# Five of 32 one-hot groups on ScalarE in three tiles of four, and gate groups ahead of up products

## Chip, core, metric

One of the eight cores of a Trainium2 chip runs the kernel. The metric is device time in microseconds (us) of one execution. TensorE (PE in the profile) multiplies matrices, VectorE (DVE), ScalarE (ACT) and GpSimd (POOL) work elementwise, SyncE (SP) issues DMAs. Each engine runs its own list of instructions in order and waits on semaphores that others raise.

## What is computed

Eight sequences of 1024 tokens of 128 channels go through a product-key expert layer, a mixer with running sums, and the same expert layer again. The expert layer, for four heads and 128 keys a side:

```python
sx, ix = top_k(sim[0], 8); sy, iy = top_k(sim[1], 8)
scores, pos = top_k(sx[..., :, None] + sy[..., None, :], 8)      # of 64 pairs
indices = take(ix * 128 + iy, pos)                               # of 2048 experts
ew = einsum('btd,bthkd->bthk', h, down_embed[indices])
ew = silu(ew) * softmax(scores)
experts = einsum('bthk,bthkd->btd', ew, up_embed[indices])
out = silu(h @ w_gate.T) * (h @ w_up.T) @ w_down.T + experts
```

The layer's input is normalised, its output is halved and added to x. The mixer: q, k, v from x; running sums of exp(k) and exp(k) v; their ratio times sigmoid(q); a gated product; a projection.

## The kernel before

**Blocks and passes.** Tokens are cut into 16 blocks of 512 (4 tiles of 128). Each block goes through the expert layer twice, which makes 32 *passes*: `schedule` writes `body(n, ...)` of each engine for n = -2 to 31, by hand, in one fixed order. `body(n)` works at the experts of pass n, at the choice of experts of pass n + 1 (similarities of tiles 2 and 3, ranking), at the first similarities of pass n + 2 (tiles 0 and 1, after turning its x), and at the stages 0 to 3 of mixers: `mixed(n, j)` is the block whose mixer is at stage j. Up to pass 17 the mixers start in every odd pass, so even passes hold the stages 1 and 3 and odd ones 0 and 2; in passes 20 to 24 all four stages of four mixers stand in each pass (*full* passes); after 27 there are none.

**The experts without a gather.** All 2048 experts are evaluated. `experts_down(n, t)` (L491 to L493, three f16 matmuls per 128 experts) gives h times `down_embed` for tile t in four banks; ScalarE's `take_down` (L610) applies Silu into `sg[t % 2]`. The index of an expert is 128 a + b. VectorE's `one_hot(n, t)` (L1095) compares `iota_b` with the b of each slot for 32 groups of 128 slots into `hot_b[:, t % 2]`, one instruction of 4096 columns. A small product of one-hot a and softmax weight (`vw`, by VectorE) is spread by DMA into `vbd`. `gates(n, t)` on TensorE (L515, 64 matmuls in two halves) multiplies the two to the weight of each expert for each token, in `gate`; VectorE's `weigh(n, t, h)` (L1105) multiplies half h into `sg`; `experts_up(n, t)` (L526, 16 f32 matmuls which the trace shows as 32, then L530) multiplies by `up_embed` into `acc`.

**Waits.** `gates(n, t)` waits for `one_hot(n, t)` and, by half, for `weigh` of the tile before; `experts_up(n, t)` waits for both halves of `weigh(n, t)`. The products into `stream` use three banks in turn (`stream_uses`, a list of the uses in TensorE's order; `empty` waits until the use three before has been taken out by ScalarE or VectorE), so a fourth group of `experts_down` waits for the Silu of the first. VectorE's `halve` (L1019) stands behind the wait for `sims(n+2, 0)`. ScalarE's `take_sims(n+1, 3)` (L602, L604) waits for `where_y(n+1, 1)` (L960) on VectorE, which reads the buffer last; then come `statistics(n+2)` (L654 to L661), in passes with a mixer at stage 0 also `mix_statistics` (L668 to L676), and `take_down(n, 2)`. L694 (`take_z`) takes the flip of z; L736 (`take_sum`) waits for the running sums; L626 to L630 (`store_twice`) double the turned coordinates, on which VectorE's L1064 waits. L1116 is `divisor`, L1137 `mix_residual`; both free a bank.

Of the kernel before, what the change touches and what calls it, by code (L numbers as in the profile page):

```python
# [26 lines left out]
P = 128  # L27
TPB = 4
# [15 lines left out]
def emit(nc, x, w_qkv_t, w_swiglu_t, w_out_t, w_queries, keys_t, down_t, up, w_gu_t, w_down_t, out):  # L44
# [5 lines left out]
    with ExitStack() as ctx:  # L50
# [50 lines left out]
        half = sb("half", [P, 2 * TPB * H * K, K // 2], F16)  # L101
        picked = sb("picked", [P, 2, TPB * H, K])
        wkv = sb("wkv", [P, 2, 2, TPB, P])
        ab = sb("ab", [P, 2, TPB * SL], F16)
        wexp = sb("wexp", [P, TPB * H, K])
        wsum = sb("wsum", [P, TPB * H])
        ab_t = sb("ab_t", [P, 2, TPB * GR], F16)
        a_2 = sb("a_2", [P, TPB * GR, 2], F16)
        b_2 = sb("b_2", [P, 2, TPB * GR, 2], F16)
        w_t = sb("w_t", [P, TPB * GR])  # L110
# [280 lines left out]
        def _(pe):  # L391
# [112 lines left out]
            def gates(n, t):  # L504

                if t < 2:
                    pe.wait_ge(vbd_in if t else vbd0_in, 64 * (n + 1))
                pe.wait_ge(hot_d, 4 * n + t + 1)
                for h in range(2):
                    wait(pe, sg_d, 8 * n + 2 * t + h - 1)  # L510
                    for i in range(16):
                        g = 16 * h + i
                        o = gate[:, h, i // 8, (i % 8) * 64:(i % 8 + 1) * 64]
                        for part in range(2):
                            mm = pe.matmul(o, hot_b[:, t % 2, g, :],  # L515
                                           vbd[:, t, :, g, part, :],
                                           start=(part == 0), stop=(part == 1))
                    mm.then_inc(g_mm, 1)
# [14 lines left out]
            def body(n, cur, nxt, second, odd):  # L533

                for m in mixed(n, 3):
                    turn_y(m)
                if nxt:
                    sims(n + 1, 2, 1 - odd)
                if cur:
                    experts_down(n, 1, odd)  # L540
                for m in mixed(n, 3):
                    gate_and_up(m)
                if cur:
                    gates(n, 0)
                if nxt:
                    sims(n + 1, 3, 1 - odd)

                if cur:
                    gates(n, 1)
                    experts_up(n, 0, odd)  # L550
                    experts_down(n, 2, odd)
                    experts_up(n, 1, odd)
                for m in mixed(n, 3):
                    turn_h(m)

                if cur:
                    gates(n, 2)
                    experts_down(n, 3, odd)
                if second and n > -2:
                    turn(n + 2)  # L560
                if cur:
                    experts_up(n, 2, odd)
                for m in mixed(n, 3):
                    mix_out(m)
                for m in mixed(n, 2):
                    running_sums(m)

                if cur:
                    gates(n, 3)
                for m in mixed(n, 0):  # L570
                    turn_z(m)
                if second:
                    sims(n + 2, 0, odd)
                if n == -1:
                    pe.wait_ge(wsplit, 2)
                    pe.wait_ge(w_late, 16 * 5)
                if nxt:
                    experts_down(n + 1, 0, 1 - odd)
                    mlp_up(n + 1, 1 - odd)
                if second:  # L580
# [14 lines left out]
        def _(act):  # L595
# [27 lines left out]

            def store_twice(m, odd):
                act.wait_ge(tail_d, at(m, "a_t"))
                act.copy(a_2[:], ab_t[:, 0, :, None].broadcast_to(twice)).then_inc(twice_d, 1)  # L626
                act.wait_ge(tail_d, at(m, "w_t"))
                act.copy(w_2[:, 0], w_t[:, :, None].broadcast_to(twice)).then_inc(twice_d, 1)
                act.wait_ge(tail_d, at(m, "b_t"))
                act.copy(b_2[:, odd], ab_t[:, 1, :, None].broadcast_to(twice)).then_inc(twice_d, 1)  # L630

            def take_turned(m, odd):
                act.wait_ge(xt_d, m + 1)
# [120 lines left out]
            def body(n, cur, nxt, second, odd):  # L754
                if n == -1:
                    act.wait_ge(w_early, 32)
                    act.copy(down[:, 0, :], down_stage).then_inc(whi, 1)
                    act.copy(wgu[:, 0, :], gu_stage).then_inc(whi, 1)

                for m in mixed(n, 3):  # L760
                    take_y(m)
                if nxt:
                    take_sims(n + 1, 2)
                if cur:
                    take_down(n, 1)
                for m in mixed(n, 3):
                    take_gate(m)
                if second and n > -2:
                    rows_there(n + 2)
                if nxt:  # L770
                    take_sims(n + 1, 3)
                if second and n > -2:
                    statistics(n + 2)
                for m in mixed(n, 0):
                    mix_statistics(m)

                if cur:
# [12 lines left out]

                if nxt:
                    act.wait_ge(tail_d, at(n + 1, "shifted"))
                    act.activation(wexp[:], wexp[:], ACT.Exp).then_inc(exp_d, 1)
                    for m in mixed(n, 1):
                        exponentials(m)
                    act.activation(table_one[:], ones[:, 0:1], ACT.Silu)
                for m in mixed(n, 0):
                    take_z(m)
                if second:
                    take_sims(n + 2, 0)  # L800
                if nxt:
                    take_down(n + 1, 0)
                    take_mlp(n + 1, 1 - odd)
                if second:
                    take_sims(n + 2, 1)
                for m in mixed(n, 0):
                    take_qkv(m)
                if nxt:
                    store_twice(n + 1, 1 - odd)
                for m in mixed(n, 0):  # L810
                    mean_squares(m)

# [116 lines left out]
        def _(dve):  # L929
# [107 lines left out]
            def coordinates(n):  # L1037

                flat = "p m k -> p (m k)"
                dve.wait_ge(tail_d, at(n, "wsum"))  # L1040
                dve.reciprocal(wsum[:], wsum[:]).then_inc(tail_d, 1)
                dve.wait_ge(tail_d, at(n, "picked"))
                dve.tensor_scalar(ab[:, 0, :], picked[:, 0].rearrange(flat), float(NA - 1), None, ALU.min).then_inc(tail_d, 1)
# [6 lines left out]
                dve.tensor_tensor(ab[:, 1, :], bclamp, picked[:, 1].rearrange(flat), ALU.max).then_inc(tail_d, 1)  # L1050

            def to_slots(n):

                dve.wait_ge(tail_d, at(n, "a"))
                dve.transpose(ab_t[:, 0, :], ab[:, 0, :]).then_inc(tail_d, 1)
# [3 lines left out]
                dve.transpose(ab_t[:, 1, :], ab[:, 1, :]).then_inc(tail_d, 1)  # L1059

            def first_hot(n):

# [27 lines left out]
            def one_hot(n, t, odd):  # L1090

                wait(dve, g_mm, 8 * n + 2 * t - 2)
                if t == 0:
                    dve.wait_ge(twice_d, 3 * n + 3)
                dve.tensor_tensor(by_pair(hot_b[:, t % 2]), by_pair(iota_b[:, None, :].broadcast_to([P, GR, P])),  # L1095
                                  b_2[:, odd, t * GR:(t + 1) * GR, None, :].broadcast_to([P, GR, P // 2, 2]),
                                  ALU.is_equal).then_inc(hot_d, 1)

            def weigh(n, t, h):
# [213 lines left out]
```

## Time and profile before

| | |
|---|---|
| median of 3 runs | 1746.75 us (1743.89 to 1748.92) |
| profiled execution, its own time | 1749.66 us |
| its span, first to last instruction | 1747.7 us |
| PE, PEld (weight loads), DVE, ACT, POOL busy | 1584.2, 1418.0, 1578.3, 1038.6, 364.9 us |
| mean granted clock of TensorE | 0.979 of full speed |

A row of the timeline is start, duration, engine, line, operation, output<-inputs, shape and count; in brackets the engine's idle time before it and what ended it. Matmuls are pipelined: a row's end lies 0.16 us behind the moment at which the next matmul may start, so a bubble is the bracket's figure plus 0.16.

### The profile page before, as it was taken

Reading aid. Unit: us, or ns where it says so; the run is one execution under the profiler, and the core shown is the slowest. Engines: PE = TensorE matmul, PEld = TensorE weight load, DVE = VectorE, ACT = ScalarE, POOL = GpSimd, SP = SyncE. Lnnn points to the kernel's source line nnn. Section 1 sums busy time; section 2 is a strip of 40 time slices with the busy share of each in tenths; the row PEclk is TensorE's granted clock in tenths of the full one; section 3 lists DMA queues with packets and bytes.
Section 4 is the critical chain, followed back from the end, with each engine's and each line's share of the span. In section 5 each row is a group of like instructions: output and inputs, shape, how many; then the busy total and the mean of one; then the engine's idle time right before and its main releaser. Section 6 shows DMA issues by size and latency. Waiting matters only on the chain.

```text
span 1747.7 us, 54514 instructions
## 1 busy us (share of the span) xinstructions
PE 1584.2 (91%) x21680; PEld 1418.0 (81%) x21680; DVE 1578.3 (90%) x6045; ACT 1038.6 (59%) x2820; POOL 364.9 (21%) x303
## 2 busy tenths in 40 slices
PE   3889999899999989899898998998989899899997
PEld 1778888897888888788797887887878798788887
DVE  5999999899998989989999988887888899999995
ACT  4556666565757646666665666666567655455441
POOL 3112211222021222202222112312330232011100
PEclk8999999999999999999999999999999999999999
DMA  5111110011110111111011110110111011110011
GB/s 168 26 26 26 27 26 12 16 26 26 26 32 3 25 32 26 32 26 26 8 26 32 26 32 2 26 32 1 26 32 26 2 32 32 32 26 19 22 32 38
DMA packets 34094, 48.59 MB, mean 28 GB/s; under 512 B 4528, under 2 KB 14896, under 8 KB 33712
## 3 DMA queue, kind: packets, MB, share of 16 engines
q1 hardware_dynamic: 33840, 45.11, 11.2%
q8 instruction: 171, 2.80, 0.7%
q14 instruction: 83, 0.68, 0.1%
HBM read 7.34 MB, written 4.19 MB: 7 GB/s over the span
## 4 chain that ended last, share of the span: by engine, by line
PE 45%; DVE 35%; ACT 10%; issue 6%; DMA 2%; SPq 1%; POOL 0%; ACTq 0%; DVEq 0%; POOLq 0%
PE acc L526 16%; DVE sg L1105 7%; PE gate L515 6%; DVE hot_b L1095 5%; DVE idx_y L960 4%; PE stream L491 3%; PE stream L429 2%; PE stream L492 2%; PE stream L493 2%; DVE idx_x L956 2%; DVE pos L986 2%; PE acc L530 2%; DVE vw L1076 2%; PE stream L442 2%; ACT unused L658 2%
## 5 line engine op out<-in xcount | busy, mean ns | idle before, releaser
L526 PE MATMUL acc<-upw,sg 128*128 128x128 f32 x4096 | 501.4, 282 | 24.2 <-DVE sg L1105 24.2
L526 PEld LDWEIGHTS acc<-upw,sg 128*128 128x128 f32 x4096 | 484.4, 197 | 33.7 <-DVE sg L1105 31.6
L610 ACT ACTIVATE sg<-stream 128x512 f32<-128x512 f32 x512 | 301.3, 596 | 198.5 <-PE stream L493 175.5
L1105 DVE TENSOR_TENSOR sg<-sg,gate 128x1024 f32<-128x1024 f32 x256 | 305.8, 1211 | 112.0 <-PE gate L515 112.0
L491 PE MATMUL stream<-xs,down 128*128 128x128 f16 x2048 | 356.3, 221 | 54.2 <-ACT sg L610 33.9
L493 PE MATMUL stream<-xs,down 128*128 128x128 f16 x2048 | 356.1, 221 | 0.0
L492 PE MATMUL stream<-xs,down 128*128 128x128 f16 x2048 | 356.1, 221 | 0.0
L515 PEld LDWEIGHTS gate<-vbd,hot_b 128*128 128x128 f16 x8192 | 260.1, 99 | 53.4 <-DMA vbd<-vw 45.6
L515 PE MATMUL gate<-vbd,hot_b 128*128 128x64 f16 x8192 | 268.4, 194 | 37.4 <-DMA vbd<-vw 23.6
L1095 DVE TENSOR_TENSOR hot_b<-iota_b,b 128x4096 f16<-128x4096 f16 x128 | 289.7, 2284 | 0.0
L491 PEld LDWEIGHTS stream<-xs,down 128*128 128x128 f16 x2048 | 202.2, 99 | 71.9 <-ACT sg L610 36.6
L906 POOL TENSOR_TENSOR act_g<-act_g,act_u 128x1024 f32<-128x1024 f32 x32 | 75.6, 2361 | 847.2 <-DVE hot_b L1095 847.2
L492 PEld LDWEIGHTS stream<-xs,down 128*128 128x128 f16 x2048 | 202.3, 99 | 5.2 <-issue 0.3
L493 PEld LDWEIGHTS stream<-xs,down 128*128 128x128 f16 x2048 | 202.5, 99 | 0.0
L602 ACT COPY cand_x<-stream 128x64 f32<-128x64 f32 x128 | 27.2, 212 | 290.4 <-DVE idx_y L960 218.0
L604 ACT COPY sim<-stream 128x512 f32<-128x512 f32 x256 | 138.8, 597 | 1.7 <-PE stream L481 1.7
L960 DVE FIND_INDEX8 idx_y<-top_y,sim 128x8 uint16<-128x128 f32 x512 | 137.1, 284 | 0.0
L942 DVE MAX8 cand_x<-sim 128x8 f32<-128x128 f32 x512 | 110.6, 278 | 8.2 <-issue 8.2
L479 PE MATMUL stream<-keyw,xs 128*128 128x512 f16 x256 | 99.0, 387 | 15.2 <-DVE y L1116 6.1
L947 DVE MAX8 top_y<-sim 128x8 f32<-128x128 f32 x512 | 109.7, 276 | 0.0
L480 PE MATMUL stream<-keyw,xs 128*128 128x512 f16 x256 | 98.7, 385 | 0.0
L481 PE MATMUL stream<-keyw,xs 128*128 128x512 f16 x256 | 98.5, 385 | 0.0
(145 smaller groups left out, 2707.6 us busy)
## 6 DMA issues: line engine op xcount, KB each, us to landing
vbd<-vw SPq DMA_DIRECT2D x128, 192.0 KB, 3.8
vbd<-vw SPq DMA_DIRECT2D x128, 64.0 KB, 2.0
out<-x_all SPq DMA_DIRECT2D x16, 256.0 KB, 3.5
sg<-down_t SPq DMA_DIRECT2D x1, 1024.0 KB, 8.3
x_all<-x SPq DMA_DIRECT2D x1, 512.0 KB, 4.6
sg<-w_gu_t SPq DMA_DIRECT2D x1, 256.0 KB, 6.3
w_qkv<-w_qkv_t SPq DMA_DIRECT2D x1, 192.0 KB, 2.8
sg<-w_queries SPq DMA_DIRECT2D x1, 128.0 KB, 4.0
```

What stands on the lines that cost most here:

```text
L491: pe.matmul(o, down[:, 0, e], xs[:, odd, 0, tok], start=True, stop=False)
L492: pe.matmul(o, down[:, 0, e], xs[:, odd, 1, tok], start=False, stop=False)
L493: mm = pe.matmul(o, down[:, 1, e], xs[:, odd, 0, tok], start=False, stop=True)
L515: mm = pe.matmul(o, hot_b[:, t % 2, g, :], vbd[:, t, :, g, part, :], start=(part == 0), stop=(part == 1))
L526: pe.matmul(acc[:, t, :], sg[:, t % 2, a, :], upw[:, a, :], start=(a == 0), stop=False)
L604: act.copy(sim[:, t % 2, j * 512:(j + 1) * 512], keys).then_inc(sim_out, 1)
L610: act.activation(sg[:, t % 2, 4 * j:4 * j + 4, :].rearrange("p a t -> p (a t)"), bank(f"down {t}", m, j), ACT.Silu).then_inc(dn_out, 1)
L942: dve.max(cand_x[:, t * H + h, NA:], keys_x(t)[h]).then_inc(top_d, 1)
L947: dve.max(top_y[:, t * H + h, :], keys_y(t)[h]).then_inc(top_d, 1)
L960: dve.max_index(idx_y[:, t * H + h, :], top_y[:, t * H + h, :], keys_y(t)[h]).then_inc(top_d, 1)
L1095: dve.tensor_tensor(by_pair(hot_b[:, t % 2]), by_pair(iota_b[:, None, :].broadcast_to([P, GR, P])), b_2[:, odd, t * GR:(t + 1) * GR, None, ...
L1105: dve.tensor_tensor(s, s, g, ALU.mult).then_inc(sg_d, 1)
```

## The change

Three things are changed. (1) In tiles 1, 2 and 3 of each pass VectorE's one-hot makes 27 of the 32 groups; ScalarE's new `one_hot(n, t)` makes groups 27 to 31: for each group |b - iota| (Abs, with the slot's b as bias) into `apart`, then one Relu of 1 - |b - iota| over 640 columns into `hot_b`. `gates` waits for both. For this b is kept in f32 (`b_id`, `b_t`). (2) On TensorE gates 2 stands ahead of `experts_up(1)`, gates 3 ahead of `experts_up(2)`, the mixer's output product and running sums; `experts_up(1)` stands behind `turn_h` and gates 2. (3) On ScalarE `mix_statistics` moves behind `take_down(n, 2)`, `take_sum` behind the exponentials, `store_twice` ahead of `take_qkv`.

```diff
 @@ tensor: gates
                 pe.wait_ge(hot_d, 4 * n + t + 1)
+                if t:
+                    pe.wait_ge(hot_s, 3 * n + t)
 @@ tensor: body
                     gates(n, 1)
                     experts_up(n, 0, odd)
                     experts_down(n, 2, odd)
-                    experts_up(n, 1, odd)
                 for m in mixed(n, 3):
                     turn_h(m)
                 if cur:
                     gates(n, 2)
+                    experts_up(n, 1, odd)
                     experts_down(n, 3, odd)
                 if second and n > -2:
                     turn(n + 2)
-                if cur:
-                    experts_up(n, 2, odd)
+                if cur:
+                    gates(n, 3)
                 for m in mixed(n, 3):
                     mix_out(m)
                 for m in mixed(n, 2):
                     running_sums(m)
-                if cur:
-                    gates(n, 3)
+                if cur:
+                    experts_up(n, 2, odd)
 @@ scalar
+            def one_hot(m, t):
+                act.wait_ge(tail_d, at(m, "b_t"))
+                wait(act, hot_s, 3 * m + t - 1)
+                for g in range(GV, GR):
+                    act.activation(apart[:, g - GV, :], iota_b[:], ACT.Abs, scale=-1.0,
+                                   bias=b_t[:, t * GR + g:t * GR + g + 1]).then_inc(apart_d, 1)
+                act.wait_ge(apart_d, (GR - GV) * (3 * m + t))
+                wait(act, g_mm, 8 * m + 2 * t - 2)
+                act.activation(hot_b[:, t % 2, GV:, :].rearrange("p g b -> p (g b)"),
+                               apart[:].rearrange("p g b -> p (g b)"), ACT.Relu, scale=-1.0, bias=1.0).then_inc(hot_s, 1)
 @@ scalar: body
                     take_down(n, 1)
+                    one_hot(n, 1)
...
                     statistics(n + 2)
-                for m in mixed(n, 0):
-                    mix_statistics(m)
+                    one_hot(n, 2)
                     take_down(n, 2)
                 for m in mixed(n, 3):
                     take_h(m)
+                for m in mixed(n, 0):
+                    mix_statistics(m)
                 if cur:
                     take_down(n, 3)
+                    one_hot(n, 3)
...
-                for m in mixed(n, 2):
-                    take_sum(m)
...
                     act.activation(table_one[:], ones[:, 0:1], ACT.Silu)
+                for m in mixed(n, 2):
+                    take_sum(m)
...
+                if nxt:
+                    store_twice(n + 1, 1 - odd)
                 for m in mixed(n, 0):
                     take_qkv(m)
-                if nxt:
-                    store_twice(n + 1, 1 - odd)
 @@ vector
+                wait(dve, apart_d, 3 * (GR - GV) * n)
+                dve.transpose(b_t[:], b_id[:]).then_inc(tail_d, 1)
...
+                groups = GV if t else GR
+                dve.tensor_tensor(by_pair(hot_b[:, t % 2, 0:groups]),
```

TensorE in an even pass, from the turn of x behind `experts_down(n, 3)` to the first similarities of pass n + 2. Before:

```order
L493 MATMUL stream<-xs,down 128x128
L405 MATMUL stream<-ident,xn 128x128 x4
L526 MATMUL acc<-upw,sg 128x128 x16
L530 MATMUL acc<-wdn,act_g 128x128 x2
L470 MATMUL stream<-w_o,flipped 128x128 x4
L515 MATMUL gate<-vbd,hot_b 128x64 x64
L479 MATMUL stream<-keyw,xs 128x512
```

Now:

```order
L499 MATMUL stream<-xs,down 128x128
L411 MATMUL stream<-ident,xn 128x128 x4
L523 MATMUL gate<-vbd,hot_b 128x64 x64
L476 MATMUL stream<-w_o,flipped 128x128 x4
L534 MATMUL acc<-upw,sg 128x128 x16
L538 MATMUL acc<-wdn,act_g 128x128 x2
L485 MATMUL stream<-keyw,xs 128x512
```

The gate group (L515, now L523) stood behind `experts_up(2)` and the mixer's output product and stands ahead of both.

ScalarE in an even pass, from `statistics(n+2)` to the copies of the turned x. Before:

```order
L654 ACTIVATE scaled,centre<-x_all 128x128 x4
L658 ACTIVATE unused,spread_2<-scaled,centre 128x128 x4
L661 ACTIVATE veps<-spread_2 128x4
L610 ACTIVATE sg<-stream 128x512 x4
L752 COPY flipped<-stream 128x512
L610 ACTIVATE sg<-stream 128x512 x4
L634 CAST xs<-stream 128x512
L636 COPY x_t<-stream 128x512
```

Now:

```order
L673 ACTIVATE scaled,centre<-x_all 128x128 x4
L677 ACTIVATE unused,spread_2<-scaled,centre 128x128 x4
L680 ACTIVATE veps<-spread_2 128x4
L644 ACTIVATE apart<-iota_b,b_t 128x128 x5
L648 ACTIVATE hot_b<-apart 128x640
L618 ACTIVATE sg<-stream 128x512 x4
L771 COPY flipped<-stream 128x512
L618 ACTIVATE sg<-stream 128x512 x4
L644 ACTIVATE apart<-iota_b,b_t 128x128 x5
L648 ACTIVATE hot_b<-apart 128x640
L653 CAST xs<-stream 128x512
L655 COPY x_t<-stream 128x512
```

A one-hot (L644 and L648) stands ahead of the first Silu group (`take_down(n, 2)`), and another between the second (`take_down(n, 3)`) and the turned x.

ScalarE in a full pass, from the mixer's scaling of x to the flip of z. Before:

```order
L687 ACTIVATE x_all<-x_all,shift_12,gain_x 128x128 x4
L736 COPY sum_kv<-stream 128x512
L793 ACT_TABLE_LOAD
L793 ACTIVATE wexp<-wexp 128x128
L726 ACTIVATE wkv<-wkv,rqk 128x128 x4
L729 ACTIVATE q_exp<-q_exp,rqk 128x128 x4
L731 ACTIVATE q_exp<-q_exp 128x512
L796 ACT_TABLE_LOAD
L796 ACTIVATE table_one<-ones 128x1
L694 COPY flipped<-stream 128x512
```

Now:

```order
L706 ACTIVATE x_all<-x_all,shift_12,gain_x 128x128 x4
L813 ACT_TABLE_LOAD
L813 ACTIVATE wexp<-wexp 128x128
L745 ACTIVATE wkv<-wkv,rqk 128x128 x4
L748 ACTIVATE q_exp<-q_exp,rqk 128x128 x4
L750 ACTIVATE q_exp<-q_exp 128x512
L816 ACT_TABLE_LOAD
L816 ACTIVATE table_one<-ones 128x1
L755 COPY sum_kv<-stream 128x512
L713 COPY flipped<-stream 128x512
```

The copy of the running sums (L736, now L755) moved from ahead of the exponentials and their table loads to behind them.

## Rows read from the trace of the kernel before

**Rows 1.** Waits, whole span: us in total, times, longest us.
```profile
DVE sg L1105 <- PE gate L515: 112.0, 48, 8.4
...
PE stream L491 <- ACT sg L610: 33.9, 16, 2.3
...
DVE pick L1064 <- ACT a L626: 27.1, 17, 4.2
...
PE acc L526 <- DVE sg L1105: 24.2, 32, 1.6
...
PE stream L491 <- ACT flipped L694: 14.5, 7, 2.8
```

**Rows 2.** Groups of instructions: busy us, mean ns | idle us before.
```profile
L1095 DVE TENSOR_TENSOR hot_b<-iota_b,b 128x4096 f16<-128x4096 f16 x128 | 289.7, 2284 | 0.0
...
L683 ACT ACTIVATE scaled<-x_all,shift,r 128x128 f32<-128x128 f32 x64 | 26.5, 499 | 0.0
...
L726 ACT ACTIVATE wkv<-wkv,rqk 128x128 f32<-128x128 f32 x64 | 20.2, 386 | 0.0
...
L634 ACT CAST xs<-stream 128x512 f16<-128x512 f32 x32 | 18.6, 580 | 8.3 <-PE stream L405 8.3
...
L757 ACT CAST down<-sg 128x2048 f16<-128x2048 f32 x1 | 1.9, 1902 | 0.0
```

**Rows 3.** Timeline of pass 8, ScalarE and TensorE, pieces.
```profile
479.94 0.60 ACT L610 ACTIVATE sg<-stream 128x512 f32<-128x512 f32 x1
...
488.99 2.55 ACT L610 ACTIVATE sg<-stream 128x512 f32<-128x512 f32 x4 [2.01 <-PE stream L493]
491.44 0.58 ACT L634 CAST xs<-stream 128x512 f16<-128x512 f32 x1
...
490.74 0.61 PE L405 MATMUL stream<-ident,xn 128*128 128x128 f32 x4
492.06 0.49 PE L526 MATMUL acc<-upw,sg 128*128 128x128 f32 x2 [0.71 <-DVE sg L1105]
```

**Rows 4.** Timeline of TensorE: marks of passes 3, 8, 10, 17, 20, 21.
```profile
239.14 0.38 PE L479 MATMUL stream<-keyw,xs 128*128 128x512 f16 x1 [0.67 <-DVE y L1116]
...
498.94 0.38 PE L479 MATMUL stream<-keyw,xs 128*128 128x512 f16 x1
...
602.41 0.38 PE L479 MATMUL stream<-keyw,xs 128*128 128x512 f16 x1
...
968.55 0.38 PE L479 MATMUL stream<-keyw,xs 128*128 128x512 f16 x1 [0.68 <-DVE y L1116]
...
1145.49 0.38 PE L479 MATMUL stream<-keyw,xs 128*128 128x512 f16 x1
...
1205.44 0.38 PE L479 MATMUL stream<-keyw,xs 128*128 128x512 f16 x1
```

**Rows 5.** Timeline, passes 9 and 21: TensorE's waits, ScalarE's L726.
```profile
520.94 0.47 PE L515 MATMUL gate<-vbd,hot_b 128*128 128x64 f16 x10 [2.24 <-DMA vbd<-vw]
...
530.85 0.23 PE L491 MATMUL stream<-xs,down 128*128 128x128 f16 x1 [1.76 <-ACT sg L610]
...
1203.98 1.26 ACT L726 ACTIVATE wkv<-wkv,rqk 128x128 f32<-128x128 f32 x4
...
1204.84 0.52 PE L405 MATMUL stream<-ident,scaled 128*128 128x128 f32 x3 [1.14 <-DVE x_all L1137]
...
1209.12 0.29 PE L491 MATMUL stream<-xs,down 128*128 128x128 f16 x1 [2.22 <-ACT flipped L694]
```

**Rows 6.** Cores; stretches of the span (PEclk: granted clock); timeline of L526.
```profile
core 0: 1747.7 us, clock 0.979
...
0.00:100.00 100.00, 65.83 (x747) 50.34 (x748) 79.04 (x392) 51.69 (x133) 23.66 (x28) 0.90 0.31 85
...
426.88 5.42 PE L526 MATMUL acc<-upw,sg 128*128 128x128 f32 x32
...
474.91 3.82 PE L526 MATMUL acc<-upw,sg 128*128 128x128 f32 x32
```

More of the change, by code:

```diff
@@ L35 @@
 SL = H * K
+GV = 27
 NP = 2 * K + (K - 2) * 2
@@ L103, in emit @@
         wkv = sb("wkv", [P, 2, 2, TPB, P])
-        ab = sb("ab", [P, 2, TPB * SL], F16)
+        a_id = sb("a_id", [P, TPB * SL], F16)
+        b_id = sb("b_id", [P, TPB * SL])
         wexp = sb("wexp", [P, TPB * H, K])
         wsum = sb("wsum", [P, TPB * H])
-        ab_t = sb("ab_t", [P, 2, TPB * GR], F16)
+        a_t = sb("a_t", [P, TPB * GR], F16)
+        b_t = sb("b_t", [P, TPB * GR])
+        apart = sb("apart", [P, GR - GV, P], F16)
         a_2 = sb("a_2", [P, TPB * GR, 2], F16)
@@ L177, in emit @@
         hot_d = sem("hot_d")
+        apart_d = sem("apart_d")
+        hot_s = sem("hot_s")
         g_mm = sem("g_mm")
@@ L625, in store_twice @@
                 act.wait_ge(tail_d, at(m, "a_t"))
-                act.copy(a_2[:], ab_t[:, 0, :, None].broadcast_to(twice)).then_inc(twice_d, 1)
+                act.copy(a_2[:], a_t[:, :, None].broadcast_to(twice)).then_inc(twice_d, 1)
                 act.wait_ge(tail_d, at(m, "w_t"))
@@ L629, in store_twice @@
                 act.wait_ge(tail_d, at(m, "b_t"))
-                act.copy(b_2[:, odd], ab_t[:, 1, :, None].broadcast_to(twice)).then_inc(twice_d, 1)
+                act.copy(b_2[:, odd], b_t[:, :, None].broadcast_to(twice)).then_inc(twice_d, 1)
+            def one_hot(m, t):
[8 more added lines that the diff above has]
+                               apart[:].rearrange("p g b -> p (g b)"), ACT.Relu, scale=-1.0, bias=1.0).then_inc(hot_s, 1)
             def take_turned(m, odd):
@@ L773, in body @@
                     statistics(n + 2)
+                if cur:
+                    one_hot(n, 2)
+                    take_down(n, 2)
+                for m in mixed(n, 3):
+                    take_h(m)
                 for m in mixed(n, 0):
@@ L777, in body @@
                 if cur:
-                    take_down(n, 2)
-                for m in mixed(n, 3):
-                    take_h(m)
-                if cur:
                     take_down(n, 3)
+                    one_hot(n, 3)
                 if second and n > -2:
@@ L1042, in coordinates @@
                 dve.wait_ge(tail_d, at(n, "picked"))
-                dve.tensor_scalar(ab[:, 0, :], picked[:, 0].rearrange(flat), float(NA - 1), None, ALU.min).then_inc(tail_d, 1)
+                dve.tensor_scalar(a_id[:], picked[:, 0].rearrange(flat), float(NA - 1), None, ALU.min).then_inc(tail_d, 1)
                 dve.tensor_scalar(bclamp, picked[:, 0].rearrange(flat), float(NA), float(P - 1), ALU.is_ge,
@@ L1049, in coordinates @@
                 dve.wait_ge(tail_d, at(n, "bclamp"))
-                dve.tensor_tensor(ab[:, 1, :], bclamp, picked[:, 1].rearrange(flat), ALU.max).then_inc(tail_d, 1)
+                dve.tensor_tensor(b_id[:], bclamp, picked[:, 1].rearrange(flat), ALU.max).then_inc(tail_d, 1)
             def to_slots(n):
                 dve.wait_ge(tail_d, at(n, "a"))
-                dve.transpose(ab_t[:, 0, :], ab[:, 0, :]).then_inc(tail_d, 1)
+                dve.transpose(a_t[:], a_id[:]).then_inc(tail_d, 1)
                 dve.wait_ge(tail_d, at(n, "weight"))
@@ L1058, in to_slots @@
                 dve.wait_ge(tail_d, at(n, "b"))
-                dve.transpose(ab_t[:, 1, :], ab[:, 1, :]).then_inc(tail_d, 1)
+                wait(dve, apart_d, 3 * (GR - GV) * n)
+                dve.transpose(b_t[:], b_id[:]).then_inc(tail_d, 1)
             def first_hot(n):
@@ L1094, in one_hot @@
                     dve.wait_ge(twice_d, 3 * n + 3)
-                dve.tensor_tensor(by_pair(hot_b[:, t % 2]), by_pair(iota_b[:, None, :].broadcast_to([P, GR, P])),
-                                  b_2[:, odd, t * GR:(t + 1) * GR, None, :].broadcast_to([P, GR, P // 2, 2]),
+                groups = GV if t else GR
+                dve.tensor_tensor(by_pair(hot_b[:, t % 2, 0:groups]),
+                                  by_pair(iota_b[:, None, :].broadcast_to([P, groups, P])),
+                                  b_2[:, odd, t * GR:t * GR + groups, None, :].broadcast_to([P, groups, P // 2, 2]),
                                   ALU.is_equal).then_inc(hot_d, 1)
```

## The prediction, before the run

> **What bounds the kernel now.** The page's busy times come first: TensorE and VectorE are both busy for nine tenths of the span, so neither total decides; what decides is which waits stand on the loop that both run. The table of waits is next: VectorE waits 112.0 us for the gate matmuls (before `weigh`) and 27.1 us for ScalarE's `a_2`; TensorE waits 24.2 us for `weigh` ahead of `experts_up`, in all 32 passes, and 33.9 us for ScalarE's Silu of `experts_down` [rows 1]. Third, the timeline of one even pass and the marks (the first matmul of `sims(n+2, 0)`) give the length of a pass for TensorE. Between the marks of passes 3 and 17 lie 729.4 us, that is 104.2 a pair; between those of 20 and 21, 59.95 (about the shortest of the full passes, 20 to 24) [rows 4]. In pass 8 TensorE's one wait of note is 0.71 us (a second is under half of one), so an even pass is full on TensorE, and on VectorE too, which waits less still; an odd pass has waits of 1.76 and 2.24 us; a full pass has 2.3 for the Silu (the longest of that row), 0.71, 1.14 and 2.22 [rows 1, 3, 5].
>
> **Price of one ScalarE one-hot.** Five Abs of 128 columns with one per-partition operand, then a Relu over 640 columns which waits for all five. The nearest row is L726 (a 128-column Exp with one such operand): 386 ns; four of them take 1.26 us in the timeline [rows 5], thus 0.29 apart. Five: 0.386 + 4 x 0.29 = 1.55. For the Relu: 580 ns at 512 columns (L634), 1902 at 2048 (L757), 0.86 ns a column, so 0.69 at 640 [rows 2]; 0.05 for the wait on its own last Abs. Sum 2.3 us. From below 2.1 (the Relu no dearer than 512 columns), from above 2.9 (Abs as dear as L683, 499 ns, 0.40 apart). No function table is added: Abs and Relu bring no load in the order of the changed kernel, which has 64 as before.
>
> The Trainium skill ("ScalarE: Activation LUTs", "Rules for kernel authors") says to put relu and the like on VectorE, not ScalarE. That speaks against this trade, and the trace's prices agree: VectorE gives back 5/32 of 2284 ns [rows 2], 0.35 us, for 2.3 us of ScalarE. The same page ("What ACT_TABLE_LOAD costs") gives 280 ns + 0.833 a column for one operand and 93 of overlap: five Abs 1.56 and a Relu of 0.72 to 0.81; a sum by it would be 2.4.
>
> **What is removed.** VectorE: 96 x 0.35 = 34 us. It is worth something only where VectorE ends last. TensorE's 0.71 us ahead of `experts_up(2)` goes, since gates 3 now stands there; VectorE's waits for gates 2 and 3 mostly go, as each gate group comes 4.1 us earlier (one `experts_up`, L526 3.65 and L530 0.45).
>
> **What is added: wait G, ahead of gates 3, in every pass.** The new chain is TensorE -> ScalarE -> TensorE with little between. In pass 8 the last `experts_down(3)` matmul is issued by 490.74 and its Silu ends at 491.54; ScalarE's next can start at 491.44 [rows 3]. With 2.3 us of one-hot it ends at 493.75, gates 3 can start at 493.8. TensorE has only `turn` (0.45) and stands from 491.2: 2.6 us. Nothing shifts it away: the ScalarE queue puts `one_hot(n,3)` behind a Silu that TensorE feeds last. Less the 0.87 (0.71 and a matmul's 0.16) it replaces.
>
> **Wait D, inside `experts_down(2)`.** ScalarE's `take_sims(3)` waits until VectorE ends `where_y`, then come the statistics; straight behind them, at 479.94, the first Silu frees the bank for TensorE's fourth group at 480.54 [rows 3]. With 2.3 us in between it is out at 482.8; TensorE's earlier groups end at 481.0, so 1.8 us are new in even passes. In odd passes `mix_statistics` (eight activations and their sums, about 3 us) leaves this place and the one-hot (2.3) takes it, with VectorE 0.35 earlier: 1.76 (and 0.16) becomes about 1.0. In a full pass 2.3 becomes 1.7.
>
> **Pass by pass, TensorE's clock left out.** *Even 4 to 16:* + 2.6 - 0.9 + 1.8 = + 3.5. VectorE, 1.05 us lighter, then waits for `sims(n+2,0)`. *Odd 5 to 17:* + 2.6 (G) - 0.9 (ahead of `experts_up`) - 0.9 (D) - 0.8 (`vbd` DMA wait 2.24 to 1.5, since TensorE arrives later) - 0.8 (bank held by L1116, whose gates come earlier) - 0.6 (the even pass's small wait, for L1137) = - 1.4. A pair: + 2.1, from 103.5 (marks of pass 8 to pass 10) to 105.6; seven pairs: + 15. *Full 20 to 24:* + 2.6 - 0.9 - 0.7 - 1.3 (L1137) - 2.4 (L694: `take_sum` no longer holds the exponentials up, and the flip of z is taken just in time, 11.4 us after G against TensorE's 11.7) = - 2.7; `a_2` comes ahead of `take_qkv`, which removes VectorE's waits of up to 4.2 [rows 1], but TensorE is then the pace, so it adds nothing. Five: - 14, and pass 20, which has 2 us more of such waits, - 2. *18 and 19:* G is paid for by what goes, but 18 has no sums to cover the exponentials and waits 2.2 for L694: 0. *25 to 31:* no mixer's waits are there to be saved, G costs 1.7 each where VectorE does not hide it: + 7. *0 to 3:* + 2. Sum + 8.
>
> **TensorE's clock.** In the passes some waits of over 2.1 us are followed by a stretch at the lower of the two levels (1.2 GHz for 2.4): the 32 matmuls of L526 in pass 7 take 5.42 us, in pass 8 they take 3.82 [rows 6]; such a stretch costs the loop about 1.4. A mean clock of 0.979 leaves 0.021 x 1747.7 = 37 us lost, 10 of it in the first 100 us (0.90) [rows 6]; 27 / 1.7 gives some 15 stretches later. Waits above 2.1 us: most of the 16 of L491 for the Silu, some 6 for `vbd`, six of 7 for L694 [rows 1], 26 in all; so 6 in 10 bring one. After the change the waits of that size are the 32 G; at 6 in 10, 20 stretches. That is 5 more: + 7. Bounds: none, - 21; all 32, + 24.
>
> **Sum.** 1747.7 + 8 + 7 = 1762.7 span; the profiled execution's own time was 2.0 above its span: 1764.7; it ran 2.9 above the median of the three runs: 1761.8. I forecast 1762 (the likeliest case).
>
> **Rivals.**
> *The one-hot is cheaper, or the full passes give more: faster.* The place is ScalarE between the last Silu of `experts_down(3)` and gates 3. A tenth of a microsecond of price acts on G in 32 passes and on D in most: about 6 us. It decides at 15 / 6 of a tenth below 2.3, at 2.05; at 1.9 the time is 1738. For it: the waits of 2.2 to 2.8 in the late passes are large and all move [rows 1, 5]. Against: L726 is the same form of instruction.
> *VectorE's time counts in full.* 34 off, and the 24.2 of TensorE's waits [rows 1] partly: 1705 to 1715. For it: VectorE ends last in pass 8. Against: then gates 3 would have to wait for nothing, which the ScalarE queue excludes.
> *Every G brings a low clock.* + 24 for + 7: 1779. For it: 2.6 is longer than most of the waits of before, and 0.45 us of transposes is all that stands ahead of it since the f16 matmuls. Against: 10 of 26 waits passed without.
> *It cancels:* the even passes' + 3.5 against the full passes' gain, with fewer low stretches: 1743 to 1751.
>
> **Chances.** Forecast (1752 to 1771) 0.42; every G a low clock (above 1771) 0.16; cancels 0.18; cheaper one-hot 0.18; VectorE's time in full 0.06. A measurement of this kernel can tell 0.3% (5 us) from no change: faster than 1741.5 is 0.18 + 0.06 = 0.24, within 1741.5 to 1752 is 0.18, slower 0.58. Range: 1736 leaves out half of the cheaper case and all of VectorE's (0.15), 1784 leaves out a third of the low-clock case (0.05; a price of 2.4 with every clock low would be 1785).
>
> **What the new trace would show.** G: ahead of the first L523 of each pass's last gate group 2.6 us of idle, released by ScalarE's `hot_b` (L648); right if 2.3 to 2.9 in nearly all passes. Price: L644 5 x 0.29 apart, L648 0.70 to 0.81. D: L497's wait for L618 1.8 in even passes, about 1.0 in odd. VectorE: L1095's successor at 1.93 us, its wait for gates gone, a new wait for `sims(n+2,0)` of 2 to 3 us at `halve`. Marks: pairs of 105.6 and more, full passes 57. Clock below 0.979. The prediction is wrong if ScalarE reaches `one_hot(3)` before TensorE has finished `experts_down(3)` (it can't by the queue), if the one-hot costs under 2.05, or if VectorE waits less than 20 us in all, for then it would be the pace.

## The result

| | before | after |
|---|---|---|
| median (4 runs each) | 1747.58 us | 1774.95 us (1773.14 to 1777.34) |
| ratio | | 1.0161, 95% interval 1.014 to 1.0182 |
| profiled execution, span | 1747.7 us | 1774.3 us |
| mean granted clock of TensorE | 0.979 | 0.968 |

The change makes the kernel 1.6% slower. The forecast was 1762 us, in a range of 1736 to 1784: the direction and the range held, and the size was short by 13 us. The time lies above 1771, in the band to which the prediction gave 0.16, and not in that of its likeliest case. Of all runs used below one, of e7_fill, took 5906 us; it is left out of that kernel's time.

### The profile page after: what moved, and what is told of

It is laid out like the page before. It is cut to its first block, busy times and chain, and to the rows that moved or that the text cites. A ratio compares the mean times of both kernels' runs of the same rounds, so it can differ in the third digit from the quotient of the medians.

```text
span 1774.3 us, 55343 instructions
## 1 busy us (share of the span) xinstructions
PE 1594.0 (90%) x21680; PEld 1436.5 (81%) x21680; DVE 1586.6 (89%) x6045; ACT 1240.6 (70%) x3396; POOL 369.9 (21%) x303
## 4 chain that ended last, share of the span: by engine, by line
PE 66%; ACT 12%; DVE 11%; issue 8%; DMA 1%; SPq 1%; POOL 0%; ACTq 0%; DVEq 0%; POOLq 0%
PE acc L534 18%; PE gate L523 11%; PE stream L497 5%; PE stream L499 5%; PE stream L498 5%; DVE sg L1130 3%; ACT unused L677 3%; PE stream L435 2%; DVE hot_b L1119 2%; ACT sim L612 2%; ACT apart L644 2%; PE acc L538 2%; PE stream L411 2%; ACT scaled L673 2%; PE stream L485 2%
## 5 line engine op out<-in xcount | busy, mean ns | idle before, releaser
L534 PE MATMUL acc<-upw,sg 128*128 128x128 f32 x4096 | 487.3, 278 | 0.0
L534 PEld LDWEIGHTS acc<-upw,sg 128*128 128x128 f32 x4096 | 472.4, 193 | 2.2
L497 PE MATMUL stream<-xs,down 128*128 128x128 f16 x2048 | 352.9, 220 | 39.9 <-ACT sg L618 39.4
L523 PE MATMUL gate<-vbd,hot_b 128*128 128x64 f16 x8192 | 291.6, 200 | 107.4 <-issue 81.2
L523 PEld LDWEIGHTS gate<-vbd,hot_b 128*128 128x128 f16 x8192 | 280.9, 103 | 127.8 <-issue 88.6
L1130 DVE TENSOR_TENSOR sg<-sg,gate 128x1024 f32<-128x1024 f32 x256 | 304.9, 1207 | 55.3 <-PE gate L523 54.9
L498 PE MATMUL stream<-xs,down 128*128 128x128 f16 x2048 | 352.5, 219 | 0.0
L499 PE MATMUL stream<-xs,down 128*128 128x128 f16 x2048 | 352.5, 219 | 0.0
L1119 DVE TENSOR_TENSOR hot_b<-iota_b,b 128x3456 f16<-128x3456 f16 (+1 forms) x128 | 266.5, 2103 | 0.0
L644 ACT ACTIVATE apart<-iota_b,b_t 128x128 f16<-128x128 f16 x480 | 149.4, 389 | 0.1
L485 PE MATMUL stream<-keyw,xs 128*128 128x512 f16 x256 | 98.8, 386 | 6.6 <-POOL xs L870 5.0
L870 POOL TENSOR_TENSOR xs<-x_t,xs 128x512 f16<-128x512 f32 x32 | 45.1, 1410 | 265.0 <-DVE bits L1019 102.6
```

Source lines behind the costliest of these rows:

```text
L485: pe.matmul(o, xs[:, odd, 0, tok], keyw[:, 0, key], start=True, stop=False)
L497: pe.matmul(o, down[:, 0, e], xs[:, odd, 0, tok], start=True, stop=False)
L498: pe.matmul(o, down[:, 0, e], xs[:, odd, 1, tok], start=False, stop=False)
L499: mm = pe.matmul(o, down[:, 1, e], xs[:, odd, 0, tok], start=False, stop=True)
L523: mm = pe.matmul(o, hot_b[:, t % 2, g, :], vbd[:, t, :, g, part, :], start=(part == 0), stop=(part == 1))
L534: pe.matmul(acc[:, t, :], sg[:, t % 2, a, :], upw[:, a, :], start=(a == 0), stop=False)
```

## The profile after

The page's busy times and its chain of work that ended last:

```profile
PE 1594.0 (90%) x21680; PEld 1436.5 (81%) x21680; DVE 1586.6 (89%) x6045; ACT 1240.6 (70%) x3396; POOL 369.9 (21%) x303
...
PE 66%; ACT 12%; DVE 11%; issue 8%; DMA 1%; SPq 1%; POOL 0%; ACTq 0%; DVEq 0%; POOLq 0%
```

ScalarE has 202 us more work, VectorE not even less (1578.3 before), and TensorE and ScalarE carry the chain. VectorE's one-hots take 23 us less (266.5 for 289.7), but two other instructions of it take 29 more, `pick<-pick,step_x` and `rank` (25.9 for 13.4). The first, before and after:

```profile
L1003 DVE TENSOR_TENSOR pick<-pick,step_x 128x1024 f16<-128x1024 f16 x32 | 21.9, 685 | 0.0
```

```profile
L1025 DVE TENSOR_TENSOR pick<-pick,step_x 128x1024 f16<-128x1024 f16 x32 | 38.2, 1194 | 0.0
```

GpSimd's product `xs<-x_t,xs` waits for ScalarE's copies of the turned x, which now stand behind `one_hot(n, 3)`; with the change it falls on these two. The last section has the rows. The waits (us in total, times, longest) say where they meet:

```profile
PE gate L523 <- issue: 81.2, 32, 3.0
...
DVE half L1041 <- ACT sim L612: 78.5, 30, 4.6
...
DVE sg L1130 <- PE gate L523: 54.9, 18, 9.4
...
PE stream L497 <- ACT sg L618: 39.4, 29, 1.8
...
DVE pick L1087 <- ACT a L634: 16.4, 20, 3.7
```

The first row is wait G, in all 32 passes (the last two of them 2.95 us, the others 2.51). The profile names no releaser ("issue"), but the timeline below shows ScalarE's Relu ending just then. The fourth is wait D. VectorE's wait for gates fell from 112.0 to 54.9, that for `a_2` from 27.1 to 16.4, and TensorE's 24.2 ahead of `experts_up` is gone [rows 1]. In their place VectorE stands 78.5 us at `halve`: it runs ahead and is stopped by a TensorE that comes late.

The groups of the one-hot (busy, mean ns), the last one with the shapes kept apart:

```profile
L644 ACT ACTIVATE apart<-iota_b,b_t 128x128 f16<-128x128 f16 x480 | 149.4, 389 | 0.1
...
L648 ACT ACTIVATE hot_b<-apart 128x640 f16<-128x640 f16 x96 | 70.7, 736 | 3.0
...
L1119 DVE TENSOR_TENSOR hot_b<-iota_b,b 128x3456 f16<-128x3456 f16 x96 | 196.1, 2043 | 0.0
```

TensorE and ScalarE in pass 10, an even one (start, duration; the bracket is the idle time before):

```profile
605.65 0.23 PE L497 MATMUL stream<-xs,down 128*128 128x128 f16 x1 [1.47 <-ACT sg L618]
...
618.54 3.25 PE L523 MATMUL gate<-vbd,hot_b 128*128 128x64 f16 x64 [2.51 <-issue]
621.60 1.50 PE L476 MATMUL stream<-w_o,flipped 128*128 128x128 f32 x8
622.94 3.74 PE L534 MATMUL acc<-upw,sg 128*128 128x128 f32 x32
...
626.96 0.38 PE L485 MATMUL stream<-keyw,xs 128*128 128x512 f16 x1
```

```profile
602.79 1.55 ACT L644 ACTIVATE apart<-iota_b,b_t 128x128 f16<-128x128 f16 x5
604.37 0.74 ACT L648 ACTIVATE hot_b<-apart 128x640 f16<-128x640 f16 x1
605.02 2.11 ACT L618 ACTIVATE sg<-stream 128x512 f32<-128x512 f32 x4
...
613.67 2.55 ACT L618 ACTIVATE sg<-stream 128x512 f32<-128x512 f32 x4 [6.07 <-PE stream L499]
616.12 1.55 ACT L644 ACTIVATE apart<-iota_b,b_t 128x128 f16<-128x128 f16 x5
617.70 0.74 ACT L648 ACTIVATE hot_b<-apart 128x640 f16<-128x640 f16 x1
```

D: the one-hot of tile 2 runs until 605.1, the Silu starts at 605.02, TensorE goes on at 605.65. G: TensorE's next matmul would be due at 615.9, the Relu ends at 618.44, gates 3 start at 618.54. The windows of the trace (PE, PEld, DVE, ACT, POOL busy, then the granted clock) show what follows:

```profile
616.00:618.50 2.50, 0.03 (x1) 0.00 (x0) 2.46 (x32) 2.47 (x8) 0.00 (x0) 1.00 0.00 0
618.60:621.40 2.80, 2.80 (x61) 2.80 (x62) 2.77 (x6) 2.77 (x6) 1.36 (x1) 0.56 0.00 0
```

After 2.5 us in which TensorE does nothing, the gates run at a granted clock of 0.56, mostly the lower level (1.2 GHz), and take 3.25 us; the 64 matmuls of gates 2 in the same pass took 2.03.

Marks of passes 3, 8, 17, 20 and 21:

```profile
244.38 0.38 PE L485 MATMUL stream<-keyw,xs 128*128 128x512 f16 x1
...
517.77 0.38 PE L485 MATMUL stream<-keyw,xs 128*128 128x512 f16 x1
...
1008.30 0.38 PE L485 MATMUL stream<-keyw,xs 128*128 128x512 f16 x1
...
1177.38 0.38 PE L485 MATMUL stream<-keyw,xs 128*128 128x512 f16 x1
...
1234.40 0.38 PE L485 MATMUL stream<-keyw,xs 128*128 128x512 f16 x1
```

Against [rows 4]: 5.2 us are lost by the mark of pass 3, 34.5 in the seven pairs from 3 to 17 (763.9 for 729.4: a pair takes 109.1 for 104.2), 7.9 are won from 17 to 20, 13.8 in the five full passes (marks 20 to 25), and 8.6 are lost behind them: + 26.6. The low clocks of either trace are in these numbers.

## The experiments

Every ratio is to the kernel before, in runs on the same chip (its median there was 1747 to 1749 us).

| run | one-hot of ScalarE | TensorE order | median us | ratio, 95% interval |
|---|---|---|---|---|
| the change | tiles 1, 2, 3 | new | 1774.95 | 1.0161 (1.014 to 1.0182) |
| e1_order | none | new | 1630.84 | 0.9334 (0.9318 to 0.9349) |
| e2_split_only | tiles 1, 2, 3 | old | 1723.06 | 0.9859 (0.9842 to 0.9875) |
| e3_tile3_vector | tiles 1, 2 | new | 1657.28 | 0.9487 (0.9471 to 0.9502) |
| e7_fill | 1, 2, 3; TensorE kept busy in G | new | 1737.61 (3 runs) | 0.9944 (0.9925 to 0.9964) |
| e4_move3 | tile 3's moved up | new | 1658.95 | 0.9488 (0.947 to 0.9507) |
| e5_move2 | tile 2's moved up | new | 1716.03 | 0.982 (0.9804 to 0.9837) |
| e6_move23 | both moved up | new | 1618.79 | 0.9259 (0.9242 to 0.9276) |
| e14_move23_gv26 | both moved, 6 groups | new | 1618.45 | 0.9257 (0.9241 to 0.9273) |
| e9_gv30 | 2 groups in place of 5 | new | 1670.27 | 0.9553 (0.9532 to 0.9573) |
| e10_tensor_order | none; ScalarE's order old | new | 1695.78 | 0.9706 (0.9688 to 0.9724) |
| e12_mixstat | none; only `mix_statistics` moved | new | 1646.93 | 0.942 (0.9405 to 0.9436) |
| e13_store | none; only `store_twice` moved | new | 1690.28 | 0.9676 (0.9658 to 0.9694) |

### The new orders alone, and the split alone

e1_order keeps all the moves and lets VectorE make all 32 groups; e2_split_only keeps ScalarE's share and its new order, and puts TensorE's order back.

```diff
-                if t:
-                    pe.wait_ge(hot_s, 3 * n + t)
...
-                    one_hot(n, 1)
...
-                groups = GV if t else GR
+                groups = GR
```

> The changed kernel with its orders on TensorE and ScalarE, but VectorE makes all 32 one-hot groups of every tile and ScalarE none. My theory (the loss is wait G ahead of gates 3, wait D inside experts_down(2) and the low clock that follows G, all made by ScalarE's one-hot; the new order itself is good): G and D are gone and nearly all low stretches with them, VectorE becomes the pace, 1690 to 1720 us, faster than before. Rival (the new order itself costs, gates 3 ahead of experts_up(2) only changes which wait stands there): within 5 us of before or slower, 1743 or more.

> ScalarE's one-hots stay, TensorE's order is that of before (gates 2 behind experts_up(1), gates 3 behind experts_up(2)); ScalarE's moved steps stay as in the change. My theory: one_hot(3), 2.3 us, is hidden under experts_up(2) (4.1 us), G is gone; D stays at 1.5 in even passes; 1735 to 1752 us. Rival (more work on ScalarE costs by itself, by its load or by ports shared with others): 1765 or more.

Both came out faster than expected, e1_order by 60 us: 117 us faster than before. In e2_split_only G is gone from the table of waits and D stands (40.7 us in 35 waits), as expected; the rival in which ScalarE's work costs by itself was at 1765 or more. The orders are a large gain, and ScalarE's one-hot at its present places turns it into a loss of 144 (1774.95 - 1630.84). The page of e1_order:

```profile
PE 1553.0 (95%) x21680; PEld 1402.6 (86%) x21680; DVE 1573.6 (97%) x6045; ACT 1040.4 (64%) x2820; POOL 364.9 (22%) x303
```

VectorE is busy for 97% of 1630.1 us, so here it is the pace. TensorE's new order costs 52 us with the one-hot and ScalarE's new order (1723.06 to 1774.95), and gains 52 without the one-hot at ScalarE's old order (before to e10_tensor_order); with ScalarE's new order and no one-hot it was not tried. It puts gates 3 right behind the Silu of `experts_down(3)`, which is a gain as long as nothing but VectorE's long finished one-hot is needed there.

### Wait G taken away, shortened, and filled

e3_tile3_vector gives tile 3 back to VectorE, e9_gv30 cuts ScalarE's share to two groups (`GV = 30`), e7_fill leaves the wait and puts 84 useless f16 matmuls into it:

```diff
+                if t == 3:
+                    wait(pe, sg_d, 8 * n + 2 * t - 1)
+                    for k in range(FILL):
+                        pe.matmul(gate[:, 0, 0, 0:64], keyw[:, 0, 0:P], keyw[:, 0, 0:64], start=True, stop=True)
```

> The changed kernel, but VectorE makes all 32 groups of tile 3 too; ScalarE makes five groups of tiles 1 and 2 only. G alone is removed, D stays. My theory: 32 waits of 2.67 us and some 25 low stretches of 1.55 go, less what then waits for VectorE (which is the pace from about 98 us a pair): 1695 to 1725 us. Rival (G only stands where TensorE would wait for VectorE anyway, so another wait takes its place): above 1745.

> The changed kernel with 84 small f16 matmuls of no use ahead of gates 3 in each pass (2.4 us at the high clock), written to the half of gate that gates 3 overwrites; they fill wait G with work and shorten nothing. My theory: the low clock behind G disappears, 26 stretches of 1.55 us, minus 40: 1733 to 1742 us, mean clock above 0.985. Rival (the stretches cost little because VectorE is the pace after them): 1770 to 1776 us at the higher clock.

> The changed kernel with two groups on ScalarE and 30 on VectorE: two Abs and a Relu of 256 columns, 0.39 + 0.29 + 0.03 + 0.42 = 1.1 us for 2.3. G falls from 2.67 to 1.5 us, D to 0.4, and no wait is long enough for the low clock. My theory: 1775 - 32 x 1.2 - some 20 for D - 40 for the clock, 1670 to 1690 us, where VectorE begins to be the pace. Rival (the loss goes with the number of moved steps, not with the length): above 1730.

Without G the time falls by 118 us (e3), more than expected: 1657 for 1695 to 1725. With TensorE merely kept busy in it, it falls by 37.3, with the same stall (in both traces of pass 10 gates 3 start 12.9 us behind the end of D) and a granted clock of 0.993: that is the clock's share of G. With two groups G is 1.3 us in place of 2.5, D is at most 0.3, and all 32 gate groups behind G take 2.03 us, at the full clock:

```profile
PE gate L523 <- issue: 43.0, 32, 1.8
...
PE stream L497 <- ACT sg L618: 6.6, 25, 0.3
```

### Moving the one-hots up in ScalarE's queue

e4_move3 puts `one_hot(n, 3)` ahead of `take_down(n, 3)`, where ScalarE waits for TensorE anyway (6.07 us ahead of 613.67 above); e5_move2 puts `one_hot(n, 2)` ahead of `take_sims(n+1, 3)`, where it waits for VectorE; e6_move23 does both. The work is the same.

```diff
+                if cur:
+                    one_hot(n, 2)
                 if nxt:
                     take_sims(n + 1, 3)
...
-                    one_hot(n, 2)
                     take_down(n, 2)
                 for m in mixed(n, 3):
                     take_h(m)
+                if cur:
+                    one_hot(n, 3)
...
                     take_down(n, 3)
-                    one_hot(n, 3)
```

> The changed kernel, but ScalarE makes its five groups of tile 3 ahead of take_down(n, 3), in the stretch of some 6 us in which it waits for experts_down(3), and not behind it. The work of no engine changes. My theory (G is a matter of place, not of the 2.3 us of work): G and its low clock go as they did with tile 3 on VectorE (1657), and VectorE is 8 us lighter than there: 1640 to 1660 us. Rival (ScalarE's work costs wherever it stands): above 1700.

> As the run before, and ScalarE's five groups of tile 2 ahead of take_sims(n+1, 3), where it waits for VectorE, and no longer between the statistics and take_down(n, 2). G and D are gone, the whole change else stands. My theory: with both waits gone VectorE's one-hot time counts at last; 96 x 0.24 to 0.35 us below the order alone (1631): 1600 to 1615 us. Rival (TensorE's own work or ScalarE's is then the pace and the split gives nothing): 1625 to 1640.

> The changed kernel with one_hot(n,2) alone moved, ahead of take_sims(n+1,3); one_hot(n,3) stays where the change put it. Wait D should go from the trace (39.4 us in 29 passes to under 10), wait G should stay (2.5 us in some 30 passes, with its low clocks). Theory 1 (G and D are two stalls on one loop and add up): with D alone the time was 1659, with neither 1619, so D is worth 40 where G is gone and the same here: 1735, between 1725 and 1745. Theory 2 (G alone sets the length of a pass and hides what D costs): 1760 to 1775. Theory 3 (the two make each other longer): under 1725.

> Both one-hots moved (1619 us before this run), and ScalarE makes six groups of 32 in place of five: VectorE has 96 x 0.07 = 7 us less, ScalarE 96 x 0.4 = 38 us more. Theory 1 (TensorE, 96% busy, is the pace there): 1616 to 1622, no change. Theory 2 (VectorE, 95% busy, still is the pace): 1609 to 1614. Theory 3 (ScalarE's longer one-hots run into a Silu again): above 1625.

e4_move3 came as expected, and no faster than e3_tile3_vector: G was a matter of place, and what VectorE is relieved of there gained nothing. e6_move23 missed its range by 4 us (1618.79 for 1600 to 1615), between its theory and its rival. e5_move2 went as its third theory said, under 1725: the two waits together cost more than each alone.

Of the two waits each has its price. G, 116 us where D stands and 97 where it doesn't; D, 59 where G stands and 40 where it doesn't. The waits of e5_move2 and its timeline at the same place of pass 10:

```profile
PE gate L523 <- issue: 81.2, 32, 3.0
...
DVE half L1042 <- ACT sim L612: 37.1, 30, 3.5
```

```profile
592.70 2.03 PE L523 MATMUL gate<-vbd,hot_b 128*128 128x64 f16 x64 [2.51 <-issue]
```

G is the same to the hundredth as with the change, 81.2 us in 32 passes, and yet the gates behind it take 2.03 us, at the full clock. Counted by that duration (64 matmuls over 2.1 us), 25 of the 32 G waits are followed by a low clock with the change, and 11 of 32 in e5_move2; the mean clock is 0.968 and 0.981. (The trace of e5_move2 is of the run with the highest clock of its four; the others have 0.974 to 0.978, so its count is a low one.) The edit touched only D, 1.47 us of TensorE's idle time some 10 us ahead of G. It does not follow that D is what brings the low clock. With the change, passes 20 to 27 all have D and G at the same distance, and only every other one loses its clock. Passes 21 and 22:

```profile
1211.09 0.23 PE L497 MATMUL stream<-xs,down 128*128 128x128 f16 x1 [1.48 <-ACT sg L618]
...
1223.98 2.03 PE L523 MATMUL gate<-vbd,hot_b 128*128 128x64 f16 x64 [2.51 <-issue]
...
1268.11 0.23 PE L497 MATMUL stream<-xs,down 128*128 128x128 f16 x1 [1.48 <-ACT sg L618]
...
1281.00 3.48 PE L523 MATMUL gate<-vbd,hot_b 128*128 128x64 f16 x64 [2.51 <-issue]
```

Passes 28 and 30 lose it with no wait D ahead. Without D a pair of passes is shorter too (103.4 us for 109.1), so each G comes at another moment; no run tells this apart from D itself.

The prices add up to within 5 us. A G is 2.67 us (2.51 and 0.16), 32 make 85. D is 39.4 + 29 x 0.16 = 44 with the change and 40.6 + 30 x 0.16 = 45 in e4_move3. A low stretch costs 1.5 (e7_fill's even pass is 53.5, the change's 55.0); behind the first 100 us the granted clock has 26 of them with the change, 13 in e5_move2, 3 in e4_move3 and 5 in e6_move23 (the one that runs into the end of each trace left out). G with D: 85 + 23 x 1.5 = 120, measured 116. G without D: 85 + 8 x 1.5 = 97, measured 97. D with G: 44 + 13 x 1.5 = 64, measured 59. D without G: 45 - 2 x 1.5 = 42, measured 40.

The waits of e6_move23 that are left (neither G nor D is among them), and its busy times:

```profile
DVE sg L1132 <- PE gate L523: 35.2, 19, 6.3
...
PE gate L523 <- DMA vbd<-vw: 19.3, 15, 2.6
```

```profile
PE 1554.0 (96%) x21680; PEld 1403.4 (87%) x21680; DVE 1546.2 (95%) x6045; ACT 1251.2 (77%) x3396; POOL 359.8 (22%) x303
```

It beats both kernels, 7.4% under before, and e1_order by 12 us: that is all that ScalarE's share is worth, of the 27 us of busy time by which it relieves VectorE there. TensorE is now the fuller one, and a sixth group (e14) adds nothing. The Trainium skill ("ScalarE: Activation LUTs", "Rules for kernel authors") says to keep relu and the like on VectorE. By the price for each group that holds here too, and the trade still gains where ScalarE would stand idle; 5 groups at the wrong two places lose 144.

### Which of ScalarE's moves matter

e10_tensor_order has no one-hot on ScalarE, TensorE's new order and ScalarE's old one; e12_mixstat adds the move of `mix_statistics` behind `take_h`, e13_store that of `store_twice` ahead of `take_qkv`.

```diff
-                for m in mixed(n, 0):
-                    mix_statistics(m)
                 if cur:
                     take_down(n, 2)
                 for m in mixed(n, 3):
                     take_h(m)
+                for m in mixed(n, 0):
+                    mix_statistics(m)
```

> TensorE's new order alone: VectorE makes all 32 groups, ScalarE's order is that of before (mix_statistics, take_sum and store_twice in their old places). My theory: the gate groups' place is what makes VectorE wait less, so most of the 116 us of the order-only run are here: 1645 to 1675 us, the rest lost in passes 18 to 24. Rival (ScalarE's moved steps make the gain): above 1700.

> No one-hot on ScalarE, TensorE's order of the change, and of ScalarE's three moves only mix_statistics behind take_h (take_sum and store_twice stay as before). With none of the three the time was 1696, with all three 1631. Theory 1 (the Silu held up behind mix_statistics is what counts: 30.8 us of TensorE's waits in 16 passes, and 19.9 us of VectorE's for the first similarities behind them): both go, 1650 to 1672. Theory 2 (VectorE's 45.1 us for a_2 behind take_qkv count, TensorE's waits are covered by them): 1683 to 1697.

> No one-hot on ScalarE, TensorE's order of the change, and of ScalarE's three moves only store_twice ahead of take_qkv. VectorE's wait for a_2 (45.1 us in 17 passes) goes. Theory 1 (TensorE's waits for the Silu behind mix_statistics are on the loop and stay): 1680 to 1696. Theory 2 (VectorE is the pace in those passes and its wait is worth its length): 1648 to 1668.

e10_tensor_order missed its range, e12_mixstat came 3 us below that of its first theory, and e13_store as its first theory said. ScalarE's three moves are worth 65 us (to 1630.84), not the few that were left to them. The waits of e10_tensor_order:

```profile
DVE pick L1081 <- ACT a L632: 45.1, 17, 3.2
...
PE stream L497 <- ACT sg L616: 30.8, 16, 2.3
...
DVE half L1036 <- ACT sim L610: 19.9, 11, 3.5
```

Moving `mix_statistics` alone takes 49 us off, about the last two rows together (50.7; in e12's trace the one is gone, the other 3.0); moving `store_twice` alone empties the first row (1.7 left) and takes 5.5 off. Of two waits of like size, one was on the loop and one wasn't. The rest, 11 us, belongs to `take_sum` or to the moves together; that was not tried apart.

## Why the prediction was right, and where it was short

**Price of a one-hot: right.** Five Abs take 1.55 us as forecast, the Relu 736 ns (forecast 0.69, from [rows 2]); in the timeline the one-hot has ended 2.32 us after it began (616.12 to 618.44).

**Wait G: right.** 2.6 us, in every pass; measured 2.51 and 0.16.

**Wait D: right in even passes, too low in odd ones.** 1.8 forecast, 1.63 measured in most even passes (1.47 and 0.16). In the odd passes about 1.0 was forecast; from pass 5 to 17 the rows are 1.16, 0.92 and mostly 1.4 to 1.5. Part of that is the clock: in e7_fill, without low stretches, they are 0.97 to 1.29.

**VectorE's saving: mis-sized, without effect.** 1.93 us forecast for its one-hot, 2.04 measured; of the 96, 66 take 1.94 to 2.00 and 30 take 2.17 to 2.50. So 96 x 0.24 = 23 us in place of 34. That `pick<-pick,step_x` and `rank` would take 29 more was not foreseen at all, so VectorE's busy time rose. TensorE was the pace, as the prediction said, and VectorE stood 78.5 us at `halve`. The forecast there was 2 to 3 us a pass; 2.6 came.

**Stall terms pass by pass: right in sum.** Clock left out, the prediction's sum was + 8 over a kernel before with its 21 us of low clocks, so - 13 with no low clock anywhere: 1734.7. e7_fill, in which the stalls stand and the clock is 0.993, has a span of 1736.4. Its seven pairs from pass 3 to 17 take 741.8 (241.1 to 983.0), 12.4 over before; but before has four low stretches there, 6 us, so the stalls alone are + 18, against + 15. Its five full passes take 285.5, 17.0 under before, which has three there, 4 us: - 13, against - 14.

**TensorE's clock: the term that was mis-sized.** The prediction gave 20 low stretches of 1.4, that is 28 us, + 7 over before. The granted clock shows 26 behind the first 100 us (before: 15), 25 of them at G, and putting work into G gave back 37 to 38 (37.3 of the median, 37.9 of the span): + 17 over before's 21. Those 10 us are most of the 12 by which the span was off (+ 26.6 for + 15). The share of 6 in 10 was read off waits of several sorts in the kernel before, and was applied as if it belonged to a wait's length. The step that failed is that one: the two traces with identical G waits have 25 and 11, and with the change itself equal waits went both ways. What decides it stays open. The rival in which every G brings a low clock was at 1779, for all 32; with 25 of 32 the truth lies between it and the forecast.

**The rivals.** The one-hot was not cheaper than 2.05. VectorE's time did not count; it needs gates 3 to wait for nothing, and that is the state which e6_move23 makes. What the prediction did not see is how much was in that rival: it weighed it at 1705 to 1715, 33 to 43 us under before, and e6_move23 is 129 under. The gains that the moves brought (D in the odd passes, the gates' earlier start) were booked one by one against G and D, so their sum never stood in the text; e1_order shows it, 117 us, and e12_mixstat that 49 of it is `mix_statistics` alone, which the prediction had priced only as 0.9 us a pass of D and never as the wait at `halve` behind it.

## What to carry to other kernels

An in-order engine with idle time is not free capacity: the same 2.3 us cost nothing where the queue waits anyway, and several us a pass right behind the instruction that another engine feeds last and waits for next. Ask of each insertion what stands behind it in the queue and whose next instruction that releases; when a change has both a reordering and a transfer of work, time each alone, since here they were - 117 and + 144. And where a stall on TensorE is forecast, price the clock behind it as a term of its own, with all to none of the stalls as its bounds.

## What the runs showed of the hardware

- Whether a wait of 2.51 us brought the lower clock hung on more than its length: 25 of 32 did with the change, 11 of 32 in e5_move2, and of two passes with equal waits one did and the next did not. A wait of about 1.5 us some 10 us ahead was there in the trace with more of them; whether it is the reason is open. With waits of 1.3 us (e9_gv30) none of 32 was followed by it (mean clock 0.991). A stretch cost 1.5 us of a pass, and useless f16 matmuls in the wait avoided it (0.993).
- VectorE's `pick<-pick,step_x` took 0.68 or 0.69 us in every one of the 415 places, in the traces of both kernels and all the runs, where GpSimd did nothing beside it, and 1.64 to 1.66 in all 33 where GpSimd worked at the same time (17 with the change, 16 in e7_fill). GpSimd's `xs<-x_t,xs` took 1158 ns in the mean before and 1410 with the change. Pass 10:

```profile
619.57 1.36 POOL L870 TENSOR_TENSOR xs<-x_t,xs 128x512 f16<-128x512 f32 x1 [10.03 <-DVE pick L1020]
```

```profile
619.49 0.42 DVE L1023 SCALAR_TENSOR_TENSOR rank<-bits,pos 128x256 uint16<-128x256 uint16 x1
619.83 1.64 DVE L1025 TENSOR_TENSOR pick<-pick,step_x 128x1024 f16<-128x1024 f16 x1
```

- VectorE's 27-group one-hot took 1.94 or 1.95 us in the 59 places with no GpSimd work beside it (or, once, 0.03 us of it), and 1.98 to 2.50 in the 37 with it. In pass 10 one of 1.94 lies in a stretch in which GpSimd waits (its idle 11.54 ends at 603.02), one of 2.22 beside its rows:

```profile
603.02 1.01 POOL L857 TENSOR_TENSOR rstd<-veps,mhalf 128x4 f32<-128x4 f32 x1 [11.54 <-ACT veps L680]
...
605.18 1.04 POOL L866 TENSOR_TENSOR xn<-xn,rstd 128x512 f32<-128x512 f32 x1
606.18 3.36 POOL L907 TENSOR_TENSOR rqk<-msq,mhalf 128x8 f32<-128x8 f32 x1
```

```profile
598.49 1.94 DVE L1119 TENSOR_TENSOR hot_b<-iota_b,b 128x3456 f16<-128x3456 f16 x1
...
605.82 2.22 DVE L1119 TENSOR_TENSOR hot_b<-iota_b,b 128x3456 f16<-128x3456 f16 x1
```

That GpSimd's work is the cause was seen side by side, in each of these places, and not tested by a run of its own.
